# Sums by source from rows carried backwards in SBUF, two tables to add into, and lagged turns in the last stage

### What is the reference?

```python
H = jnp.matmul(x, W).reshape(n, HEADS, OUT_DIM).transpose(1, 0, 2)      # 4 heads of 32
s = H_s[:, src] + H_t[:, tgt]
s = jnp.where(s >= 0, s, ALPHA * s)
s = jnp.exp(s - jnp.max(s))
denom = jnp.zeros((HEADS, n)).at[:, src].add(s)
alpha = s / (denom[:, src] + EPS)
agg = jnp.zeros((HEADS, n, OUT_DIM)).at[:, src].add(alpha[..., None] * H[:, tgt])
agg = agg + residual(x)                                                 # x @ residual_projection
x = _layernorm(x + elu(agg))
```

### Which lines change?

`by_source` no longer fetches rows. `chunks(g, "x3")` also copies its rows into the big SBUF region `sums_all`, where they stand at a target's last edge; VectorE masks the others and carries each row backwards along the edges of the same target, from the last tile to the first. The adds alternate between two tables, and an add waits for the one two before it. Equal sources are found from keys that are broadcast from DRAM, four tiles at a time, and duplicates are counted in the stage `left`, on VectorE, so that `by_source` has its indices ready. The two tables are set to zero in the stages `gather(g, "mean")` and `gather(g, "first")`, no longer in `setup`. `last_layer` reads both tables, adds them on VectorE, and goes by the existing helper `node_turns` (a turn works on stages of several chunks, up to 8 ahead, with 4 or 8 buffers); its statistics take two rows in one instruction and the aggregation goes.

```diff
@@ setup: the store of zeros and its waits go
-            sp.wait_ge(s_const, 1)
-            sp.dma_start(g.U_dram.rearrange("(p b r) w -> p b (r w)", p=P, b=g.ZB),
-                         g.zero_row[:, None, :].to_broadcast([P, g.ZB, g.ZW])).then_inc(s_zero, 16)
             sp.wait_ge(s_w, 16 * len(g.weight_loads))
...
@@ chunks, mode "x3": one more copy
+                if mode == "x3":
+                    ACTE.activation(slots(g.sums_rows, c), L[:, :, 0:D], ACT.Copy)
                 copy(slots(g.ad, c), L[:, :, W:W + H] if mode == "h" else L[:, :, D:W], "rw")
                 yield
...
@@ gather
+    half_ring = RING // 2
+    def keys_by_tile(sp):
+        key_rows = g.key_dram.rearrange("(t p) -> t p", p=P)
+        sp.wait_ge(s("key_copied"), 2)
+        sp.dma_start(key_rows[0:P, :], g.keyT[0]).then_inc(s("key_stored"), 16)
+        sp.dma_start(key_rows[P:T, :], g.keyT[1][2 * P - T:P, :]).then_inc(s("key_stored"), 16)
+        sp.wait_ge(s("key_stored"), 32)
+        for k in range(T // half_ring):
+            if k >= 4:
+                sp.wait_ge(s("same_src"), k - 3)
+            sp.dma_start(g.keys7[k % 4], g.key_dram[k * half_ring * P:(k + 1) * half_ring * P][None, :]
+                         .to_broadcast([P, half_ring * P])).then_inc(s(f"keys{k % 4}"), 16)
     def row_of(k, j, shift=0, width=D):
...
+    zeroed = {"mean": 0, "first": 1}.get(mode)
     with nc.Block() as block:
+        if zeroed is not None:
+            @block.sync
+            def _(sp):
+                sp.wait_ge(s("zeros"), 1)
+                sp.dma_start(g.U_dram[zeroed].rearrange("(p b r) w -> p b (r w)", p=P, b=g.ZB),
+                             g.zero_row[:, None, :].to_broadcast([P, g.ZB, g.ZW])).then_inc(s("zeros_stored"), 16)
+                sp.wait_ge(s("zeros_stored"), 16)
...
         @block.gpsimd
         def _(pool):
+            if zeroed is not None:
+                nc.gpsimd.memset(g.zero_row, 0.0).then_inc(s("zeros"), 1)
             for t in range(T):
...
+                if mode == "left":
+                    pe.wait_ge(s("key"), 4)
+                    A.transpose(g.psM[0][:, 0, :], g.src_key[:, 0:P], g.ident[:])
+                    A.transpose(g.psM[1][:, 0, :], g.src_key[:, T - P:T], g.ident[:]).then_inc(s("keyp"), 1)
                 def body(k, first):
...
                 V.memset(g.sums_all[:, 0:W], 0.0).then_inc(s("zero"), 1)
                 dve.wait_ge(s("zero"), 1)
-            over(dve, body)
+            def left_values():
+                V.tensor_copy(g.tmpT[:], g.src_i[:]).then_inc(s("key"), 1)
+                V.tensor_copy(g.spare[:], g.spare_i[:]).then_inc(s("key"), 1)
+                dve.wait_ge(s("key"), 2)
+                V.tensor_scalar(g.tmpT2[:], g.dstf[:, 1:T + 1], float(N), g.spare[:, 0:1], ALU.is_equal, ALU.mult).then_inc(s("key"), 1)
+                dve.wait_ge(s("key"), 3)
+                V.tensor_tensor(g.src_key[:], g.tmpT[:], g.tmpT2[:], ALU.add).then_inc(s("key"), 1)
+                dve.wait_ge(s("keyp"), 1)
+                for i in range(2):
+                    V.tensor_copy(g.keyT[i], g.psM[i][:, 0, :]).then_inc(s("key_copied"), 1)
+                for t in range(T):
+                    dve.wait_ge(s("prod"), t + 1)
+                    V.tensor_copy(g.a_left[:, t:t + 1, :], g.psL[t % 2][:, None, 0:H]).then_inc(s("read"), 1)
+                    k, j = divmod(t, half_ring)
+                    if j == 0:
+                        dve.wait_ge(s(f"keys{k % 4}"), k // 4 * 16 + 16)
+                        if k >= 2:
+                            dve.wait_ge(s("counted"), (k - 1) * half_ring)
+                        same = g.same7[k % 2]
+                        V.tensor_tensor(same, g.keys7[k % 4].rearrange("p (j f) -> p j f", f=P),
+                                        g.src_key[:, t:t + half_ring][:, :, None].to_broadcast([P, half_ring, P]),
+                                        ALU.is_equal).then_inc(s("same_src"), 1)
+                    if j == 1:
+                        dve.wait_ge(s("same_src"), k + 1)
+                    if k >= 1 or j >= 1:
+                        kk, jj = divmod(t - 1, half_ring)
+                        if t >= 3:
+                            dve.wait_ge(s("counted"), t - 2)
+                        V.scalar_tensor_tensor(g.count_tmp[t % 2], g.same7[kk % 2][:, jj, :], 1.0, g.below[:], ALU.mult, ALU.mult,
+                                               accum_out=g.tmpT[:, t - 1:t]).then_inc(s("counted"), 1)
+                dve.wait_ge(s("counted"), T - 2)
+                V.scalar_tensor_tensor(g.count_tmp[T % 2], g.same7[(T - 1) // half_ring % 2][:, half_ring - 1, :], 1.0, g.below[:],
+                                       ALU.mult, ALU.mult, accum_out=g.tmpT[:, T - 1:T]).then_inc(s("counted"), 1)
+                V.tensor_scalar(g.tmpT2[:], g.src_key[:], -1.0, g.spare[:, 0:1], ALU.mult, ALU.add).then_inc(s("key"), 1)
+                dve.wait_ge(s("key"), 5)
+                dve.wait_ge(s("counted"), T)
+                V.scalar_tensor_tensor(g.tmpT2[:], g.tmpT[:], 0.5, g.tmpT2[:], ALU.is_gt, ALU.mult).then_inc(s("key"), 1)
+                dve.wait_ge(s("key"), 6)
+                V.tensor_tensor(g.tmpT2[:], g.tmpT2[:], g.src_key[:], ALU.add).then_inc(s("key"), 1)
+                dve.wait_ge(s("key"), 7)
+                V.tensor_copy(g.add_i[:], g.tmpT2[:]).then_inc(s("key"), 1)
+                dve.wait_ge(s("key"), 8)
+            if mode == "left":
+                left_values()
+            else:
+                over(dve, body)
             if mode in ("conv", "mean"):
                 dve.wait_ge(s("carry"), 1)
```

Buffers, of the changed lines:

```diff
-        g.U_dram = dram("U_dram", (UROWS, W))
+        g.U_dram = [dram(f"U{i}_dram", (UROWS, W)) for i in range(2)]
+        g.key_dram = dram("key_dram", (T * P,))
+        g.sums_rows = g.sums.rearrange("p (t w) -> p t w", w=W)[:, :, 0:D]
-        g.zero_row = carve(g.ZW)
+        g.lU0, g.lU1 = some(8, G4, W), some(8, G4, W)
+        g.lX, g.lV, g.lY = (some(8, G4, D) for _ in range(3))
+        g.lG = some(4, G4, D)
+        g.lden, g.lst, g.lln, g.lrs, g.lnb = some(4, G4, H), some(4, G4, 3), some(4, G4), some(4, G4), some(4, G4)
+        g.zero_row = carve(g.ZW)
+        g.keys7, g.same7 = some(4, RING // 2 * P), some(2, RING // 2, P)
+        g.keys4, g.same4, g.msg4, g.RS4 = some(4, G4 * P), some(2, G4, P), some(2, G4, W), some(2, G4, W)
+        g.lXT, g.lO = some(2, G4, D), some(4, G4, D)
```

More of the change, by code:

```diff
@@ L1975, in by_source @@
     steps = T // B
[L1977 to L2084, removed]
-                    V.tensor_tensor(g.dup[:, 3:4], g.dup[:, 2:3], src, ALU.add).then_inc(s("dup"), 1)
-                    dve.wait_ge(s("dup"), after_dup + 4)
-                    if not first:
-                        dve.wait_ge(s("added"), (k * B + (j + 1 - B)) * 16)
-                    V.tensor_copy(g.add_row[j][:], g.dup[:, 3:4]).then_inc(s("index_out"), 1)
-            over(dve, body)
@@ L2091, in by_source @@
-    ph.end()
-def last_layer(g):
-    nc, A, V, ACTE = g.nc, g.nc.tensor, g.nc.vector, g.nc.scalar
-    ph = Phase(nc, "last")
-    s = Signals(ph)
-    after, before, loaded, stored = s.after, s.before, s.loaded, s.stored
-    out_rows = g.X2
-    def rows(table, c):
-        start = N - CH if c.last else c.k * (2 * CH) + c.h * CH
-        return table[bass.ds(start, CH), :].rearrange("(p j) f -> p j f", j=G4)
-    def flat(t):
-        return t[:].rearrange("p j f -> p (j f)")
+    row = lambda t, n=1: g.sums_rows[:, t:t + n, :]
@@ new lines, in by_source, with last_layer, s, after @@
+    ph.end()
+def last_layer(g):
+    nc, A, V, ACTE, POOL = g.nc, g.nc.tensor, g.nc.vector, g.nc.scalar, g.nc.gpsimd
+    ph = Phase(nc, "last")
+    sems = {}
+    def s(name):
+        if name not in sems:
+            sems[name] = ph.sem(name)
+        return sems[name]
+    n = NCH
+    run = lambda eng, turn: node_turns(eng, n, 8, 2, turn)
+    def after(eng, name, c):
+        eng.wait_ge(s(name), c.times(1, 1))
+    def freed(eng, name, c, depth):
+        if c.since(depth):
+            eng.wait_ge(s(name), c.times(1, 1 - depth))
+    def loaded(eng, name, c, depth):
+        eng.wait_ge(s(f"load_{name}{c.slot(depth)}"), c.round(depth, 16) + 16)
+    def rows(table, c):
+        start = N - CH if c.last else c.times(CH)
+        return table[bass.ds(start, CH), :].rearrange("(p j) f -> p j f", j=G4)
+    def flat(t):
+        return t.rearrange("p j f -> p (j f)")
+    def heads(t):
+        return t.rearrange("p j (h c) -> p j h c", h=H)
+    U0, U1, X, XT, DEN, VV, Y, Gg, O = g.lU0, g.lU1, g.lX, g.lXT, g.lden, g.lV, g.lY, g.lG, g.lO
+    ST, LN, RS, NB = g.lst, g.lln, g.lrs, g.lnb
+    with nc.Block() as block:
+        @block.sync
+        def _(sp):
+            def turn(t):
+                c = t.at(8)
+                if c is not None:
+                    freed(sp, "agg", c, 8)
@@ L2126, in turn @@
                     if c.last:
-                        sp.wait_ge(s(f"store_o{1 - c.h}"), 16 * (NCH // 2))
```

(53 more changed lines are left out.)

195 lines of the change are left out of this document (83 added, 112 removed).

### Where does the old version spend its time?

The page is one execution under the profiler, slowest core; times in us unless marked ns, Lnnn a source line. Parts: engine busy times, 40 slices in busy tenths (PEclk is TensorE's granted clock), DMA queues, the critical chain, the costliest instruction groups (busy, mean ns, idle before and its releaser), DMA issues. The chain is left out here.

```text
span 7088.2 us, 86497 instructions
## 1 busy us (share of the span) xinstructions
PE 3842.5 (54%) x14186; PEld 2390.5 (34%) x14186; DVE 4596.9 (65%) x16158; ACT 1998.7 (28%) x5164; POOL 3140.2 (44%) x3446
## 2 busy tenths in 40 slices
PE   2999977778777840888651300220044643333565
PEld 1565533345333520555431200220033522222444
DVE  5999989953999852788248527821975144444566
ACT  1777721111110200555210434110022200000577
POOL 1760047766432036222652371045276756666222
PEclk9999979965999555888555755665555555555555
DMA  5333311124100431222110693032043112222454
GB/s 199 129 134 133 130 42 27 26 87 134 31 25 25 142 94 53 65 67 69 51 32 21 148 160 111 32 75 43 8 155 122 53 31 32 32 32 32 134 157 150
DMA packets 319479, 571.89 MB, mean 81 GB/s; under 512 B 71167, under 2 KB 102575, under 8 KB 319370
## 3 DMA queue, kind: packets, MB, share of 16 engines
q1 hardware_dynamic: 215882, 430.25, 17.9%
q0 software_dynamic: 103488, 140.52, 10.7%
HBM read 287.96 MB, written 285.30 MB: 81 GB/s over the span
## 5 line engine op out<-in xcount | busy, mean ns | idle before, releaser
L1702 DVE SCALAR_TENSOR_TENSOR work<-psL,w_ring,work 128x128 f32<-128x128 f32 x2352 | 699.8, 340 | 0.0
L1783 POOL DMA_INDIRECT sums_all<-gat_dram,src_slot_i x392 | 381.7, 974 | 586.1 <-PEq L1775 467.2
L1672 ACT ACTIVATE work<-psT 128x128 f32<-128x128 f32 x784 | 214.9, 278 | 1329.6 <-PE psT L1631 1329.6
L1644 PE MATMUL psL<-Wrel,work 128*128 128x512 f32 x784 | 431.9, 632 | 210.2 <-DVE work L1702 195.7
L947 DVE SCALAR_TENSOR_TENSOR work<-carry,in_first,sums_all 128x128 f32<-128x128 f32 x1176 | 433.3, 427 | 72.7 <-PE psT L702 51.6
L810 ACT ACTIVATE work<-psT 128x512 f32<-128x512 f32 x343 | 203.9, 594 | 897.6 <-PE psT L702 897.4
L2010 POOL DMA_INDIRECT U_dram<-work,add_row x196 | 311.3, 1588 | 219.7 <-DMA U_dram<-work,add_row 179.9
L1616 POOL DMA_INDIRECT work<-in_x,src_i x196 | 187.5, 957 | 497.3 <-SPq L1600 437.9
L1631 PE MATMUL psT<-ident,work 128*128 128x128 f32 x784 | 289.2, 374 | 207.6 <-DMA work<-x_dram,src_i 109.3
L1645 PE MATMUL psL<-Wrel,work 128*128 128x512 f32 x784 | 401.6, 594 | 0.0
L1933 DVE SCALAR_TENSOR_TENSOR sums_all<-sums_all,same_ring (+1 forms) x1176 | 377.6, 382 | 21.5 <-DVE same_ring L1923 11.7
(11 more groups left out here) (358 smaller groups left out, 11250.7 us busy)
## 6 DMA issues: line engine op xcount, KB each, us to landing
work<-x_dram SPq DMA_DIRECT2D x245, 256.0 KB, 2.8
x_dram<-sums_all SPq DMA_DIRECT2D x196, 256.0 KB, 2.0
gat_dram<-RW SPq DMA_DIRECT2D x147, 264.0 KB, 2.0
U_dram<-sums_all SPq DMA_DIRECT2D x1, 25872.0 KB, 69.2
sums_all<-U_dram SPq DMA_DIRECT2D x98, 264.0 KB, 2.6
sums_all<-in_x SPq DMA_DIRECT2D x98, 256.0 KB, 2.7
z_dram<-sums_all SPq DMA_DIRECT2D x98, 256.0 KB, 2.0
x_dram<-work SPq DMA_DIRECT2D x98, 256.0 KB, 2.7
```

The lines of the kernel that those rows point to most:

```text
L1644: A.matmul(out[:, 0:512], g.T2[j % 2], g.Wrel[layer][:, 0:512], start=True, stop=True)
L1702: ins = V.scalar_tensor_tensor(out, p, w, out, ALU.mult, ALU.add)
L1783: nc.gpsimd.indirect_dma_start(g.sums_all[:, (t + 1) * W:(t + 2) * W], None, g.gat_dram, bass.IndirectOffsetOnAxis(g.src_slot_i[:, t:t + 1 ...
```

### How fast was the old version?

| what | us |
|---|---|
| median of 3 executions (lowest, highest) | 7096.63 (7087.47, 7097.89) |
| the profiled execution: its own time | 7089.91 |
| the profiled execution: span of the trace | 7088.2 |
| first and last scattered add of `by_source` issued at | 5749.4, 6568.2 |
| first and last load of the table in `last_layer` issued at | 6576.8, 7062.9 |
| store of zeros into the table, issued at, time to landing | 43.6, 69.2 |
| busy over the span: TensorE, VectorE, ScalarE, GpSimd | 3842.5, 4596.9, 1998.7, 3140.2 |

### What did the forecast say?

It took the scattered adds' latency to pace the sums by source, where no engine is full, and VectorE, with ScalarE close, the last stage. 7097 - 403 - 75 + 12 = 6631 us; predicted 6630, range 6560 to 6720.

### Faster or slower?

Faster: a run takes 6.8% less time than it did.

The kernel takes 6609.54 us (median of 4 runs, 6607.18 to 6619.63) where the kernel before took 7097.26 (4 runs beside them): a ratio of 0.9317, 95% interval 0.930 to 0.9333, or 488 us less. The profiled execution took 6611.28 us with a span of 6609.6.

A forecast was written before the change was run, and what follows sets the result against it.

The forecast's parts named there:

- the sums by source: Late stage of 821 us: two adds share the landing, about 2.08 us a tile, 418 us in all, a gain of about 403.
- The forecast's rival: Adds to two tables do not overlap, pace stays 4.17 us; second table's reading costs 40 us; 7150 us, no chance given.
- the last stage: Last layer, 511 us: eight buffers bring the pace from 5.2 to some 4.3 us a chunk, 436 us, a gain of 75.
- the smaller terms: Counting in left, copies of x3 and zeros: a loss of 17 us, some setup gain at most; 12 in the sum.
- the stage left: Counting on VectorE fits beneath GpSimd's gathers (203 of 280 us); 12 us allowed for its start and end.
- the copies of rows: Copies of x3: a loss of 5 us allowed.
- the gain in setup: Setup: some gain, at most the same size as the 17 us loss.
- Setting the tables to zero: Zeros of the two tables: nothing net allowed.

### Why the prediction came out right, and where its steps missed

The kernel took 6609.54 us; 6630 had been forecast, between 6560 and 6720. The total fits, but not each of its steps.

**The main cause.** 393 of the 479 us between the two traces come from the sums by source, whose 196 scattered adds start every 2.18 us instead of every 4.20. Two things had to happen together. With the adds made to wait for each other again, and all else of the change kept, the pace was 3.82 us and the stage took 754 us; with the adds overlapping but one gather per tile put back on GpSimd, it was 3.30 us and 653 us; with both gone it is 2.18 us and 435 us, against 827 before. So of the 393 us the lighter stage alone gives about 74, overlap beside a gather about 175, and the rest, about 144, comes only from both (two tables in the old stage, with its short VectorE operations, were not run). The reason is that two limits lie close together once two adds share a landing: half an add's way from start to landing, about 1.8 us with the step to the next add, and GpSimd's issue time of 1.86. The forecast's rival, that adds to two tables do not overlap and the pace stays at 4.17 us, is refuted by the pace of 2.18.

**Step: the sums by source, 403 us forecast, 389 found** (393 in the stage, less 4 us of a longer fill). The size was right, the reason only in part, so that the closeness is partly luck. The forecast let a pair of adds wait for a landing 4.1 us after its start, which gives 2.08 us a tile. This took the period of the adds for the landing. The trace of the kernel before has the landing itself 3.3 us after the start of the issue (median; first line). It is much the same in the changed kernel when the loads of keys for equal sources are left out (second line):

```profile
U_dram<-work,add_row POOLq DMA_INDIRECT x196, 3.3
U_dram<-work,add_i POOLq DMA_INDIRECT x177, 3.4
```

The other 0.84 us of the old 4.17 lay between a landing and the start of the next add. There every add waited for three semaphores. In the changed kernel with its adds put in series, an add that waits for one semaphore starts 0.27 us after the landing, and one that waits for two 0.75 us after it; that the number of waits is the cause fits this, but was not tried. So with adds in series and no gather most adds are followed by the next after about 3.6 us, and half of it, 1.8 us, lies beneath GpSimd's own 1.55 + 0.30 us: in three gaps of four the landing no longer sets the pace. What lifts the mean from 1.86 to 2.18 us was not in the forecast. The broadcast load of keys for each group of four tiles (256 KB) makes one landing in four late, so that waits add 0.26 us a tile, and lengthened issues add 0.06. With these loads left out from the fifth group on, the waits for landings fell from 68 to 26 us and the stage by 39 us. The forecast also gave VectorE about 1.1 us a tile from operations of 687 ns; three of these for four tiles make 0.52, the carried row had no price, and 0.74 was found (144.8 us for 195 adds). VectorE stayed beneath the pace either way.

The Trainium skill's page "DMA: Bandwidth & Descriptors", section "Rules for kernel authors", says why the adds waited at all: an accumulating DMA reads its destination and writes it later, and nothing holds the bytes in between, so one must wait for the earlier one's semaphore. No run here took that wait away without a second table, so none shows a lost sum.

**Step: the last stage, 75 us forecast, 108 found.** The forecast took 4 us of VectorE work a chunk and 0.3 us of waits. The work came out as forecast (386 busy us for 98 chunks, 3.94), but by luck: the forecast's own terms, 3.46 us less 0.37 for the aggregation and 0.69 more for the sum of the tables, make 3.78 and not 4, and 0.55 of the 3.94 is one operation that became longer beside GpSimd's multiply, as told below, while others cost less than before. The waits were too large: with loads eight chunks ahead VectorE is at work for 320 of 320 us in the middle of the stage, while before it stood idle for 172 of 511. So the gain is 153 us of idle time less 47 us of more work. That VectorE is the limit was shown by leaving out the sum of the two tables and the second load: the stage fell by 54 us, and ScalarE took over with 269.84 of 270 us in its middle. DMA, at a share of 0.82 (forecast 0.8), was not the limit: VectorE had nothing to wait for.

**Step: the smaller terms, a loss of 12 us net, found as 18** (the 4 us of longer fill are counted with the sums by source). The forecast named 12 us for the stage left and 5 for the copies of rows, which make 17; its sum took 12, and the gain in setup that would make up the rest did not come. The stage left, in which duplicates are now counted, lost 16 us. It was not its start or end, as the forecast had it: 24 of its 196 gather issues take 1.32 to 1.74 us instead of 0.94, as told below. Setting the tables to zero cost nothing in the stages that now do it (the 196 gathers of the mean stage start in 244.4 us, before 243.8), and gave nothing in setup, which ended at the same time (first store of the next stage at 155.5 us, before 155.4): the store of zeros, landed at 112.8 us, had not been what setup ended on. The copies of rows in x3 cost no time: from that stage's first scattered store to the first gather of left it is 326.2 us, before 327.8.

So the errors were of opposite sign: 33 us too little gain for the last stage, 14 too much for the sums by source and 6 too little loss in the small terms. The forecast's 466 us of gain and these make the 479 between the two traces.

### What carries over to other kernels?

The chain of scattered adds here, each waiting for the last, was paced by the time from start to landing and by the step from a landing to the next start; read the two apart, as only a landing recorded in the trace is a landing. A second target let two adds share this time until the issuing engine's own time was reached, so count that time first and clear the queue of other work together with the split, as either alone gave here 74 or 175 of 393 us. Give the second target its price where it is read: here 54 us in the last stage. Where every engine has idle time in a stage, sum the busiest engine's work for one chunk and expect a deeper pipeline to come near that sum, as here; then look which operations the new order puts side by side, as one of them may take longer there.

### What did the runs show of the hardware that was not expected?

**GpSimd's issue of an indirect DMA stretches when a long VectorE operation with two operands in SBUF is already under way.** In the stage left after the change, 24 gathers took 1.32 to 1.74 us instead of 0.94, and each of the 24 began during one of the 28 comparisons of seven tiles of keys on VectorE (128x896) and ended 0.81 to 0.82 us after that comparison did. One of them in the timeline, with the gather ahead of it:

```profile
5515.87 0.94 POOL L1645 DMA_INDIRECT work<-x_dram,src_i  x1 [0.30 <-issue]
5516.78 1.09 DVE L1810 TENSOR_TENSOR work<-work,src_key 128x896 f32<-128x896 f32 x1
5517.12 1.57 POOL L1645 DMA_INDIRECT work<-x_dram,src_i  x1 [0.31 <-issue]
5519.00 0.94 POOL L1645 DMA_INDIRECT work<-x_dram,src_i  x1 [0.30 <-PE psT L1660]
```

A gather that began ahead of the comparison was not stretched, even where nearly all of it lay beside one:

```profile
5498.72 0.95 POOL L1645 DMA_INDIRECT work<-x_dram,src_i  x1 [0.30 <-issue]
5498.76 1.09 DVE L1810 TENSOR_TENSOR work<-work,src_key 128x896 f32<-128x896 f32 x1
```

The summed issue time of these gathers rose from 185.3 to 201.3 us, the 16 us that the stage lost. A rival was the key load that also comes once in seven tiles; in the sums by source a like stretching (1.81 against about 1.56 us) stayed when the key loads were taken out, while VectorE's operations stayed.

**VectorE loses in turn to GpSimd's multiply.** In the last stage the sum that completes ELU (L2322, both operands in SBUF) takes 1.28 us beside GpSimd's multiply L2240:

```profile
6402.34 1.05 POOL L2240 TENSOR_TENSOR sums_all<-sums_all 128x512 f32<-128x512 f32 x1 [2.90 <-DVE sums_all L2356]
6402.64 1.29 DVE L2322 SCALAR_TENSOR_TENSOR sums_all<-sums_all 128x512 f32<-128x512 f32 x1
6403.85 0.68 DVE L2327 SCALAR_TENSOR_TENSOR sums_all<-sums_all 128x512 f32<-128x512 f32 x1
```

L2327, an operation of the same shape with no multiply beside it, takes 0.68. In 95 of 98 chunks L2322 began while the multiply was under way and ended 0.54 to 0.55 us after it; the other three, at the stage's end, had no multiply beside them and took 0.68 us. Before the change a multiply of the same length ran beside other VectorE operations, and the sum that completes ELU took 0.70 us; the one of 98 that did run beside it took 1.00. So the new order of the turn brought this loss. At 0.55 us more a chunk (1246 against 696 ns) it is about 54 us on the engine that sets the stage; moving the multiply to another place of the turn was not tried.

The Trainium skill's page "SBUF — State Buffer", section "Who interferes with whom", says that a VectorE instruction with two SBUF inputs contends with a GpSimd instruction that reads SBUF, and that the order of issue decides who blocks. The trace agrees: L2322, begun after the multiply, took 1.29 against 0.68 us, and a gather was stretched only when the comparison had begun first. The same section says that a `tensor_tensor` was not seen to stall a DMA issued from GpSimd, and infers that making descriptors needs the write interface. Here 24 of the 28 comparisons, each a `tensor_tensor`, stretched the issue of an indirect DMA, by 0.4 to 0.8 us; the measurement decides.
